# Slab 0's scale made in two halves, with the first three tiles multiplied half by half and a new order of tiles

## The diff under test

Slab 0's degrees, their inverse square root and the scaled features (s_hi, s_lo) are made for blocks 0 and 1 first and for blocks 2 and 3 after that, each half from the pieces that it needs: pieces 0.0 to 0.3 for the first, all of 0.0 to 0.6 for the second. Of the first three tiles in the order (now 00, 30, 40) all first halves become units 0, 1, 2, and the second halves units 3, 4, 5. The lists of tiles and of first loads and the set of pieces summed by VectorE are new; from the fourth tile on a tile's halves stand together as before. Where the kernel used `2 * g + 2` for the units done with tile g it now uses `used(g)`.

```diff
+EARLY = 3
...
-    40:0p 30:0p 00:0p 10:0p 31:0p 20:0p 11:0p 21:0p 41:0p 50:0p 51:0p 22:0p 42:0p 60:0e 32:0p 52:0p 61:0e 33:0p 62:0e 43:0p
+    00:0p 30:0p 40:0p 10:0p 31:0p 21:0p 11:0p 20:0p 50:0p 41:0p 51:0p 22:0p 42:0p 60:0e 52:0p 32:0p 61:0e 33:0p 43:0p 62:0e
...
-    0.0 30 0.1 0.2 00 40 0.3 0.4 0.5 0.6 50 1.0 1.1 1.2 1.3 1.4 10 1.5 11 31 2.0 41 2.1 20 21 2.2 2.3 22 2.4 51 3.0 3.1 42
-    52 60 3.2 32 33 3.3 61 4.0 62 4.1 43 63 4.2 44 70 74 54 53 5.0 55 5.1 64 6.0 73 66 71 65 72 76 75 77
+    0.0 0.1 0.2 0.3 0.4 30 00 0.5 0.6 1.0 1.1 40 1.2 31 10 1.3 1.4 1.5 20 11 21 2.0 2.1 2.2 22 41 50 51 2.3 2.4 60 3.0 42 32
+    52 33 3.1 3.2 3.3 61 4.0 62 43 63 54 4.1 4.2 44 70 55 53 64 5.0 74 5.1 71 73 66 6.0 65 72 75 77 76
...
+def unit_of(g, half):
+
+    return half * EARLY + g if g < EARLY else 2 * g + half
+
+
+HALF_AT = {unit_of(g, half): (g, half) for g in range(len(TILE_ORDER)) for half in range(2)}
+
+
+def used(g):
+
+    return unit_of(g, 1) + 1
...
-BY_VECTOR = {(0, 2), (0, 3), (1, 0), (1, 2), (1, 4), (1, 5), (2, 1), (3, 1), (5, 1)}
+BY_VECTOR = {(0, 2), (0, 5), (1, 0), (1, 1), (2, 0), (2, 1), (2, 4), (3, 2), (4, 0), (4, 1), (5, 0)}
...
+        if i == 0:
+            step("DVE", ("rows_copied", 0), ("rows", SUMMED[0][-1]))
+        else:
+            old_deg = ("deg", i - SUM_BANKS) if i > SUM_BANKS else ("deg", 0, 1)
+            step("DVE", ("row_sum", i), ("rows", SUMMED[i][-1]), *([old_deg] if i >= SUM_BANKS else []),
+                 *[("piece", i, k) for k in range(len(PIECES[i]))])
+        if i == 0:
+            for half in range(2):
+                step("PE", ("deg", 0, half), ("rows_copied", 0), *([("deg1", 0, 0)] if half else []))
+                step("DVE", ("deg1", 0, half), ("deg", 0, half), *[("piece", 0, k) for k in range(len(PIECES[0])) if min(PIECES[0][k])[0] <= 2 * half + 1], us=0.4)
+                step("POOL", ("dpow", 0, half), ("deg1", 0, half))
+                step("ACT", ("s_hi", 0, 0, half), ("dpow", 0, half), ("h0", 0))
+                step("DVE", ("s_lo", 0, 0, half), ("s_hi", 0, 0, half))
+            continue
...
-        for u in (2 * g, 2 * g + 1):
+        for half in range(2):
+            u = unit_of(g, half)
...
-                after.append(("s_lo", layer, c))
+                after.append(("s_lo", layer, c, half) if (layer, c) == (0, 0) else ("s_lo", layer, c))
...
+                if name == "rows_copied":
+                    dve.wait_ge(rows_taken, count("PE", "rows", SUMMED[0][-1]))
+                    nc.vector.tensor_copy(row_part[0][:], row_ps[0]).then_inc(rows_summed, 1)
...
-                if name == "deg1":
+                if name == "deg1" and which[0] == 0:
+                    part_no = which[1]
+                    a, b = 2 * part_no, 2 * part_no + 2
+                    landing = [("piece", 0, k) for k in range(LAST) if min(PIECES[0][k])[0] < b]
+                    dve.wait_ge(pieces_act, max(count("ACT", *n) for n in landing if n[1:] not in BY_VECTOR))
+                    if any(n[1:] in BY_VECTOR for n in landing):
+                        dve.wait_ge(pieces_dve, max(count("DVE", *n) for n in landing if n[1:] in BY_VECTOR))
+                    nc.vector.tensor_reduce(deg1[:, 0, a:b], above[:, 0, a:b, :], mybir.AxisListType.X, ALU.add).then_inc(above_summed, 1)
+                    dve.wait_ge(deg_ready, part_no + 1)
+                    dve.wait_ge(above_summed, part_no + 1)
+                    nc.vector.scalar_tensor_tensor(deg1[:, 0, a:b], deg_ps[:, a:b], 1.0, deg1[:, 0, a:b], ALU.add,
+                                                   ALU.add).then_inc(deg1_ready, 1)
+                if name == "deg1" and which[0]:
...
-                    if (layer, c) not in known:
-                        pe.wait_ge(s_lo_ready, s_count(layer, c))
-                        known.add((layer, c))
+                    if (layer, c, hh) not in known:
+                        pe.wait_ge(s_lo_ready, s_count(layer, c, hh))
+                        known.update((layer, c, half) for half in range(2) if (layer, c) != (0, 0) or half <= hh)
...
-                    pool.wait_ge(deg1_ready, i + 1)
-                    nc.gpsimd.tensor_tensor(d_of(i), deg1[:, i, :], minus_half[:], ALU.pow).then_inc(d_ready, 1)
+                    pool.wait_ge(deg1_ready, i + 2 if i else which[1] + 1)
+                    a, b = (0, TILES) if i else (2 * which[1], 2 * which[1] + 2)
+                    nc.gpsimd.tensor_tensor(d_of(i)[:, a:b], deg1[:, i, a:b], minus_half[:, a:b], ALU.pow).then_inc(d_ready, 1)
```

More of the change, by code:

```diff
@@ L45 @@
 SPLIT_ORDER = """
-    40:0p 30:0p 00:0p 10:0p 31:0p 20:0p 11:0p 21:0p 41:0p 50:0p 51:0p 22:0p 42:0p 60:0e 32:0p 52:0p 61:0e 33:0p 62:0e 43:0p
-    63:0e 70:0e 44:0p 53:0p 54:0p 74:0e 64:0e 55:0p 73:0e 65:0e 66:0e 75:0e 46:0e 77:0e 45:0e 67:0e 34:0e 56:0e 47:0e 26:0e
-    76:0e 72:0e 57:0e 36:0e 71:0e 25:0e 37:0e 35:0e 16:0e 23:0e 24:0e 05:0e 27:0e 14:0e 17:0e 13:0e 01:0e 12:0e 06:0e1p
-    05:1p 67:1p 15:0e 17:1p 15:1p 04:0e1p 07:0e1p 14:1p 03:0e1p 02:0e 35:1p 02:1p 36:1p 57:1p 56:1p 16:1p 25:1p 34:1p 46:1p
@@ new lines @@
+    63:0e 70:0e 54:0p 44:0p 53:0p 74:0e 64:0e 73:0e 55:0p 65:0e 75:0e 66:0e 46:0e 17:0e 71:0e 67:0e 45:0e 36:0e 47:0e 77:0e
+    72:0e 56:0e 57:0e 76:0e 35:0e 16:0e 37:0e 34:0e 23:0e 25:0e 13:0e 24:0e 26:0e 27:0e 05:0e 01:0e 14:0e 12:0e 06:0e1p
+    05:1p 67:1p 15:0e 17:1p 15:1p 04:0e1p 07:0e1p 14:1p 03:0e1p 35:1p 02:0e 02:1p 34:1p 37:1p 56:1p 36:1p 16:1p 57:1p 25:1p
+    24:1p 27:1p 46:1p 12:1p 13:1p 47:1p 23:1p 45:1p 26:1p 00:1e 10:1e 22:1e 01:1e 11:1e 33:1e 32:1e 20:1e 21:1e 30:1e
+    50:1e2p 31:1e 44:1e 40:1e2p 41:1e2p 42:1e2p 51:1e2p 43:1e 55:1e 66:1e 43:2p 53:1e2p 52:1e2p 76:1e 60:1e 70:1e 65:1e
@@ new lines @@
+    61:1e 54:1e 54:2p 62:1e2p 63:1e 64:1e2p 72:1e 65:2p 73:1e2p 74:1e 75:1e2p 77:1e 71:1e 71:2p 72:2p 60:2p 76:2p 61:2p
+    63:2p 66:2e 10:2p 44:2e 46:2e 74:2p 30:2p 70:2p 32:2p 67:2e 25:2e 77:2e 56:2e 55:2e 23:2e 47:2e 57:2e 31:2p 22:2e 45:2e
+    27:2e 14:2e 24:2e 13:2e 20:2p 11:2e 12:2e 21:2p 16:2e 37:2e3p 36:2e 34:2e 15:2e 35:2e3p 33:2e 26:2e 17:2e3p 36:3p 24:3p
+    34:3p 26:3p 13:3p 25:3p 27:3p 23:3p 04:2e 45:3p 46:3p 47:3p 00:2e 03:2e3p 06:2e 12:3p 05:2e 06:3p 02:2e 01:2e 05:3p
+    67:3p 15:3p 07:2e 66:3e 56:3p 16:3p 02:3p 65:3e 14:3p 52:3e 04:3p 57:3p 07:3p 53:3e 62:3e 33:3e 31:3e 54:3e 63:3e 64:3e
@@ L59 @@
+    30:3e 01:3p 60:3e 32:3e 73:3e 61:3e 71:3e 40:3e 00:3e 70:3e 11:3e 75:3e 76:3e 51:3e 74:3e 72:3e 55:3e 77:3e 41:3e 50:3e
+    21:3e 10:3e 43:3e 42:3e 20:3e 22:3e 44:3e
 """
 FIRST_ORDER = """
-    0.0 30 0.1 0.2 00 40 0.3 0.4 0.5 0.6 50 1.0 1.1 1.2 1.3 1.4 10 1.5 11 31 2.0 41 2.1 20 21 2.2 2.3 22 2.4 51 3.0 3.1 42
-    52 60 3.2 32 33 3.3 61 4.0 62 4.1 43 63 4.2 44 70 74 54 53 5.0 55 5.1 64 6.0 73 66 71 65 72 76 75 77
+    0.0 0.1 0.2 0.3 0.4 30 00 0.5 0.6 1.0 1.1 40 1.2 31 10 1.3 1.4 1.5 20 11 21 2.0 2.1 2.2 22 41 50 51 2.3 2.4 60 3.0 42 32
@@ L102 @@
 WHOLE = {g for g, (i, c, jobs, _) in enumerate(TILE_ORDER) if [layer for layer, _ in jobs] == [1] and (i, c) in WHOLE_AT}
-HALVES = [u for u in range(UNITS) if u // 2 not in WHOLE]
+HALVES = [u for u in range(UNITS) if HALF_AT[u][0] not in WHOLE]
 NO = {u: n for n, u in enumerate(HALVES)}
@@ L184, in uses @@
 def uses(layer, c):
-    return 2 * max(g for g, t in enumerate(TILE_ORDER) if t[1] == c and layer in [j for j, _ in t[2]]) + 2
+    return max(used(g) for g, t in enumerate(TILE_ORDER) if t[1] == c and layer in [j for j, _ in t[2]])
 def whole_uses(c):
-    return max([2 * g + 2 for g in WHOLE if TILE_ORDER[g][1] == c], default=0)
-US = dict(hi=1.02, lo=1.2, stats0=1.5, ln0=1.3, h0=1.64, rows=1.1, eye=1.8, row_sum=0.9, deg=1.0, deg1=0.2, dpow=1.5, part=0.6,
+    return max([used(g) for g in WHOLE if TILE_ORDER[g][1] == c], default=0)
+US = dict(hi=1.02, lo=1.2, stats0=1.5, ln0=1.3, h0=1.64, rows=1.1, eye=1.8, row_sum=0.9, rows_copied=0.7, deg=1.0, deg1=0.2, dpow=1.5, part=0.6,
           sum=0.7, hT=0.6, times_w=1.1, m=2.1, dot=0.2, turn_h=0.7, hyp1=0.2, hyp1pow=1.7, hypm=0.2, hypmpow=1.7, hyp2=1.9, logs=0.4,
@@ L246, in plan @@
         step("POOL", ("ln0", i), ("stats0", i))
-        step("ACT", ("h0", i), ("ln0", i), *([("s_lo", 0, i - 2)] if i >= 2 else []))
+        step("ACT", ("h0", i), ("ln0", i), *([("s_lo", 0, i - 2) if i > 2 else ("s_lo", 0, 0, 1)] if i >= 2 else []))
         for k in range(len(PIECES[i])):
@@ L256, in plan @@
             step("PE", ("rows", g), ("landed", ("tile", g)), *([("rows", SUMMED[i][n - 1])] if n else []),
[L257 to L260, removed]
+                 *([("row_sum", i - SUM_BANKS) if i > SUM_BANKS else ("rows_copied", 0)] if i >= SUM_BANKS and not n else []))
+        if i == 0:
[12 more added lines that the diff above has]
+            continue
+        step("PE", ("deg", i), ("row_sum", i), ("deg1", i - 1) if i > 1 else ("deg1", 0, 1))
         step("DVE", ("deg1", i), ("deg", i))
@@ L280, in plan @@
             for layer, tag in jobs:
-                after.append(("s_lo", layer, c))
```

(69 more changed lines are left out.)

## The program it belongs to

```python
def layer0(x, adj, W, b):
    h = relu(layernorm(x))
    A = adj + eye(4096)
    D = 1 / sqrt(sum(A, axis=1))
    return x + relu((A * D[:, None] * D[None, :]) @ (h @ W) + b)
# layer 1: x + hyperbolic(h, adj);  layer 2: degrees as in layer 0, W.T, no relu
# layer 3: x + relu(adj @ (h @ W))
```

## Baseline

| | |
|---|---|
| median of 3 runs | 878.74 us (875.35 to 879.87) |
| the profiled execution's own time | 876.36 us |
| its span | 874.6 us |
| mean granted TensorE clock | 0.992 |
| TensorE busy | 806.0 us (92%) |
| VectorE busy | 738.4 us (84%) |
| ScalarE busy | 662.7 us (76%) |
| HBM read | 278.33 MB |

### Its profile

One profiled execution on the slowest core, in us unless ns is written; L12 is line 12 of the kernel. 1 busy time (PEld: TensorE's weight loads), 2 busy tenths in 40 slices (PEclk: granted clock), 3 DMA queues, 4 the chain that ended last, 5 costly groups with the idle time before them and its releaser, 6 DMA issues.

```text
span 874.6 us, 11151 instructions
## 1 busy us (share of the span) xinstructions
PE 806.0 (92%) x3716; PEld 624.2 (71%) x3716; DVE 738.4 (84%) x1297; ACT 662.7 (76%) x1076; POOL 180.0 (21%) x176
## 2 busy tenths in 40 slices
PE   0289999999888899999999999989999999999998
PEld 0146666567776578767787787767888888888887
DVE  3676868779978899799868878999999998899997
ACT  4658898667998768989667877876876777888773
POOL 1121123410231410201420122544201020000000
PEclk9998999999998999999999999999999999999999
DMA  8999999978666668888757867889987888999971
GB/s 356 419 419 392 422 421 399 395 284 330 229 248 233 265 256 309 308 346 334 288 221 288 317 241 286 342 329 339 330 345 287 338 307 337 387 350 383 383 322 72
DMA packets 40521, 281.15 MB, mean 321 GB/s; under 512 B 4496, under 2 KB 4624, under 8 KB 6800
## 3 DMA queue, kind: packets, MB, share of 16 engines
q1 hardware_dynamic: 39312, 278.35, 82.4%
q10 hardware_dynamic: 1152, 2.10, 0.6%
HBM read 278.33 MB, written 2.10 MB: 321 GB/s over the span
## 4 chain that ended last, share of the span: by engine, by line
PE 58%; DVE 15%; ACT 10%; DMA 10%; issue 3%; POOL 3%; SPq 0%; ACTq 0%; DVEq 0%; POOLq 0%
PE acc L1089 18%; PE acc L1092 17%; PE acc L1091 17%; DVE lo L776 9%; DMA raw<-adj_rows 4%; ACT hi L626 4%; DMA x<-x_rows 3%; DMA raw<-adj_tiles 2%; ACT h L649 2%; PE acc L1083 1%; ACT s_hi L638 1%; DVE stats L782 1%; DVE above L982 1%; PE m_ps L1103 1%; POOL ln_bias L1198 1%
## 5 line engine op out<-in xcount | busy, mean ns | idle before, releaser
L776 DVE TENSOR_TENSOR lo<-raw,hi 128x1024 fp32r<-128x1024 f32 x456 | 545.4, 1232 | 71.6 <-ACT hi L626 60.3
L626 ACT CAST hi<-raw 128x1024 fp32r<-128x1024 f32 x456 | 468.8, 1050 | 145.6 <-PE acc L1092 131.4
L1089 PE MATMUL acc<-hi,s_hi 128*128 128x512 f32 x996 | 401.2, 403 | 24.8 <-DVE s_lo L1012 9.7
L1092 PE MATMUL acc<-hi,s_lo 128*128 128x512 f32 x996 | 391.5, 393 | 0.0
L1091 PE MATMUL acc<-lo,s_hi 128*128 128x512 f32 x996 | 391.3, 393 | 0.0
L1089 PEld LDWEIGHTS acc<-hi,s_hi 128*128 128x128 f32 x996 | 188.9, 190 | 92.3 <-DVE lo L776 29.1
L1092 PEld LDWEIGHTS acc<-hi,s_lo 128*128 128x128 f32 x996 | 188.8, 190 | 40.6
L1091 PEld LDWEIGHTS acc<-lo,s_hi 128*128 128x128 f32 x996 | 189.1, 190 | 37.0 <-issue 0.7
L1196 POOL TENSOR_TENSOR ln_scale<-var_eps,minus_half 128x4 f32<-128x4 f32 x24 | 41.5, 1731 | 287.2 <-DVE minus_mean L792 287.2
L1217 POOL TENSOR_TENSOR raw<-raw,ident 128x128 f32<-128x128 f32 x64 | 49.0, 796 | 111.8 <-PE m_ps L1103 66.6
L649 ACT ACTIVATE h<-x,ln_bias,ln_scale 128x128 f32<-128x128 f32 x128 | 52.7, 483 | 20.5 <-POOL ln_bias L1198 19.1
(11 more groups left out here) (128 smaller groups left out, 469.0 us busy)
## 6 DMA issues: line engine op xcount, KB each, us to landing
raw<-adj_tiles SPq DMA_DIRECT2D x235, 1024.0 KB, 5.6
raw<-adj_rows SPq DMA_DIRECT2D x28, 1024.0 KB, 9.9
x<-x_rows SPq DMA_DIRECT2D x8, 256.0 KB, 7.0
out_rows<-x ACTq DMA_DIRECT2D x8, 256.0 KB, 2.0
w<-weights SPq DMA_DIRECT2D x1, 256.0 KB, 3.3
bias<-biases SPq DMA_DIRECT2D x1, 192.0 KB, 3.4
```

What stands on the lines that cost most here:

```text
L626: nc.scalar.copy(hi[:, NO[u] % SPLIT, :], raw[:, SLOT[n], hh * UNIT:(hh + 1) * UNIT]).then_inc(hi_ready, 1)
L776: nc.vector.tensor_tensor(lo[:, NO[u] % SPLIT, :], src, hi[:, NO[u] % SPLIT, :].bitcast(FP32), ALU.subtract).then_inc(lo_ready, 1)
L1089: nc.tensor.matmul(acc[bank][:], s_hi[layer % 2][:, j, :], a, start=run not in started, stop=False)
L1092: last = nc.tensor.matmul(acc[bank][:], s_lo[layer % 2][:, j, :], a, start=False, stop=ends)
```

## Expected

The prediction took full DMA queues (419 GB/s) to bound the kernel until slab 1's scale is made. It summed 878.7 - 1 (column 1 earlier) - 1 (new order) to about 876.7 us, range 867 to 886.

## Measured

The kernel needs nearly the same time, 0.49% less.

The changed kernel took 874.22 us (median of 5 runs, 872.59 to 874.60), the kernel before 878.74 us (875.35 to 879.87): a ratio of 0.9951 with a 95% interval from 0.9928 to 0.9974, 4.5 us faster.

The account below looks back on a forecast made before the run.

Parts of the forecast that it names:

- two gains of 1 us each: Column 1 beginning 1 us earlier, and 1 us gained by the new order at the change from layer 0 to 1.
- an earlier start of column 1: At the first tiles needing slab 1's scale: column 1 begins 1 us earlier.
- less idle time between 200 and 300 us: At the change from layer 0 to layer 1, 11 us lie idle on TensorE; the new order gains 1 us.
- a place where the new order might lose: Later layer changes: half as long again in idle time, 5.5 us; with slab 1's scale 2.5 us late, about 887 us.
- the earlier start lies off the path: At the start: beginning column 0's four tiles earlier mostly only lengthens TensorE's wait for slab 1's scale.
- The first product, forecast near 31 us: At the start: the first unit begins near 31 us instead of 41.55 us, ten microseconds earlier.
- The two savings that were named: Before the first product: three loads fewer, 7.5 us, and perhaps 2 us of waiting in the engines' orders.
- seven loads suffice instead of ten: At slab 0's scale: the first half needs only the first seven loads, three fewer, 7.5 us.
- Column 1, forecast between 2 us earlier and 2 us later: Column 1's start, previously 66.38 us: between 2 us earlier and 2 us later, taken as 1 us earlier.
- 2.5 us for the later load: At slab 1's scale: its tile 11 is the twentieth load instead of the nineteenth, 2.5 us later.
- 2 or 3 us to be won back from waits in the engines' orders: From slab 1's row sums to its power's start: 6 us counted where some 3 or 4 should do.
- The term that was mis-sized: The new tile order at the change from layer 0 to layer 1, 200 to 300 us: 1 us of gain.

Follow-up runs that it names:

- the changed kernel with the late order of before: The changed kernel with its tile order after the 106th word taken from the kernel before: 879.61 us, ratio 1.0008.
- the late order alone: The kernel before with only its tile order after the 106th word taken from the changed kernel: 875.23 us, ratio 0.9948.

## Looking back

### Why the prediction was right in its direction and wrong in its terms

**The main cause.** The kernel became 4.5 us faster (878.74 to 874.22 us, ratio 0.9951) because the new tile order gives TensorE other work while the scales, low halves and sums at the change from layer 1 to layer 2 are made: its idle time between 440 and 605 us fell from 9.06 to 4.76 us. With nothing changed but the order from the 107th entry of the tile list on, the kernel before took 875.23 us (ratio 0.9948 to 879.93 us in runs of it taken beside); with that part of the order taken back, the changed kernel took 879.61 us (1.0008). The halves of slab 0's scale, the visible part of the change, alone gave 880.02 us (1.0001).

**The forecast of 876.7 us was the sum of two gains of 1 us each, and neither came where it was placed.** One was an earlier start of column 1, the first tiles that need slab 1's scale; the other was less idle time between 200 and 300 us. The gain came from a later change of layer, which the forecast named only as a place where the new order might lose. So the direction came out right by luck, although the reading that the earlier start lies off the path was right.

**The first product, forecast near 31 us, came at 34.30 us.** The two savings that were named, 7.5 us for three loads and 2 us of waiting, give 32 us and not 31. That seven loads suffice instead of ten was right: tile 00's row sums began at 25.21 us, when the seventh load was there. The chain behind was longer than forecast. The row sums took 1.94 us; the sums of the first half's degrees stood behind two reductions of a piece on VectorE (27.81 us, 2.33 us); the power on GpSimd took 1.62 us for two columns where 1.01 us had been seen for four (the other half's took 0.70 us); and s_hi began on ScalarE only at 32.83 us, behind the row sum of a piece. The lead was 7.25 us and not ten.

**That this lead lies off the path was right, and it is what decides the start.** Four tiles of column 0 precede column 1 in both orders, and column 1 waits for slab 1's scale. With the halves alone the first product came at 33.45 us and column 1 at 68.58 us, in a time of 880.02 us.

**Column 1, forecast between 2 us earlier and 2 us later, came 3.1 us later in the profile (69.47 against 66.38 us).** The forecast took 1 us earlier; its own figures, 2.5 us for the later load against 2 or 3 us to be won back from waits in the engines' orders, give half a microsecond either way. The orders gave nothing back, and the load that mattered was another one. Slab 1's degrees were on hand by 63.49 us, but the power (65.78 us) stood again behind the next slab's layer norm on GpSimd (63.46 us, 2.05 us), and that norm waited for its own load of x, which landed at 61.8 instead of 58.7 us. The 3.1 us must not be read as a cost either: three kernels whose engines have the kernel before's orders for the first 440 us had column 1 at 66.81, 68.81 and 69.47 us in their profiles. One profile of each doesn't tell 3 us apart here. The times do better: the changed kernel with the late order of before took 879.61 us (1.0008, 0.9990 to 1.0026), so its new start is worth nothing that can be measured.

**The term that was mis-sized is the new order.** The forecast looked for its effect in the stretch from 200 to 300 us and took 1 us. That stretch was untouched (TensorE busy 88.77 us before, 88.67 after); from 200 to 310 us its waits for the chain of layer 1's maps, 5.3 us for hT and 2.7 us for h, are the same in both traces. The order gained at the next change of layer, 4.5 us of waits (9.1 to 4.6). One tile moved there ahead of a tile that waited 1.36 us for its scale gave by itself 0.22% (877.22 us, ratio 0.9978, 0.9964 to 0.9992). The forecast gain of 2 us came out as 4.5 us: inside the range, with less than half of the size.

What a table of waits for the later stretches, 440 to 605 us, would have shown ahead of the change is where 9 us could be won; it would not have shown that this order wins half of them.

### What to carry to other kernels

An earlier start is worth only what the next thing waited for also comes earlier: before splitting the first scale, look at what ends the wait for the second (here it was a layer norm in front of it on GpSimd, and that norm's load). Where an engine executes in order and is the bottleneck, list its waits by stretch; each is filled by moving a piece of ready work ahead of the instruction that waits, and it keeps its gain if nothing later waits for the moved piece. When a change bundles a mechanism with a reordering, cross the two in four kernels, as one's gain is easily credited to the other.

### What was not expected of the hardware

Finishing the first tiles sooner brought TensorE's clock down while the sums for slab 1's scale were made. In the changed kernel TensorE had no work from 51.5 to 56.2 us, and its granted clock from 58 to 66 us was 0.50 of full speed, the lower level of 1.2 GHz; over the stretch from 45 to 66 us it was 0.77 instead of 0.97. In the two other kernels with the halves it was 0.84 and 0.74 there, in the five without them 0.93 to 1.00. The row sums of slab 1 took 1.93 instead of 1.06 us and the products that turn them into degrees 1.87 instead of 1.05 us, 1.7 us more. In this trace column 1 didn't start later for it. VectorE had copied the row sums and was idle, waiting for the load of x, until 61.82 us, and the degrees, on hand at 63.49 us, had to wait for GpSimd's layer norm until 65.78 us.

The kernel before had its fall too, behind its own wait: its granted clock was 0.50 from 65 to 71 us, over the first products of column 1. The changed kernel had a second one there: from 70.37 to 73.36 us its products stood 0.43 us apart, and from 73.65 us 0.23 us. The Trainium skill, "TensorE: Matmul & The Clock Gate", Part 1 ("What's actually happening"), says that the throttled rate is the default and that activity releases it; the trace agrees in that the clock fell after stretches without work and rose again after work, with 0.43 us against 0.23 us a product.

The profiles of kernels whose engines' orders are the same up to 440 us differed by 3 us in the start of column 1 (66.38 to 69.47 us). In all eight profiles it follows the first statistics of that layer norm by 7.59 to 7.67 us, and in six of the eight VectorE waited there for the load of x. The rate of the loads differs too: in the stretch from 30 to 38 us it was 417 GB/s in the kernel before and 350 GB/s in the one with the late order alone. Why x lands earlier or later, and whether the rate is the reason, is open.
